# The feed-forward residual read from the transposed copy on TensorE, and side stages in other slots

**Profiler page.** One profiled execution on the slowest core, in us unless ns is written; L12 is line 12 of the kernel. 1 busy time (PEld: TensorE's weight loads), 2 busy tenths in 40 slices (PEclk: granted clock), 3 DMA queues, 4 the chain that ended last, 5 costly groups with the idle time before them and its releaser, 6 DMA issues. The chain is left out here.

```text
span 6069.0 us, 72804 instructions
## 1 busy us (share of the span) xinstructions
PE 5334.4 (88%) x17664; PEld 3041.6 (50%) x17664; DVE 4956.8 (82%) x6467; ACT 3842.3 (63%) x6494; POOL 4421.3 (73%) x3005
## 2 busy tenths in 40 slices
PE   5799999999999999999999999999999998749991
PEld 2355555545555555555555545555555555436660
DVE  5899899999989999998998999999999998612226
ACT  5577777777776767776776777777667766411114
POOL 3678777877887777778877887877777777524446
PEclk7899999999999999999999999999999999869995
DMA  7877777776666766766666666666666666305556
GB/s 231 287 259 243 232 235 241 241 232 230 233 233 230 237 227 229 242 233 233 233 224 231 233 226 224 229 225 228 227 221 225 233 231 219 122 28 125 119 119 229
DMA packets 486082, 1316.53 MB, mean 217 GB/s; under 512 B 54687, under 2 KB 194976, under 8 KB 485552
## 3 DMA queue, kind: packets, MB, share of 16 engines
q1 hardware_dynamic: 441424, 1242.65, 61.4%
q0 software_dynamic: 30720, 34.17, 3.1%
q10 hardware_dynamic: 13408, 34.08, 1.5%
HBM read 1189.94 MB, written 138.02 MB: 219 GB/s over the span
## 5 line engine op out<-in xcount | busy, mean ns | idle before, releaser
L543 POOL TENSOR_TENSOR st<-st,C_rows 128x1024 f32<-128x1024 f32 x1024 | 2448.5, 2402 | 423.6 <-DVE st L1155 422.6
L1155 DVE TENSOR_TENSOR_SCAN st<-dA,drive 128x1024 f32<-128x1024 f32 x1024 | 2335.8, 2281 | 182.2 <-PE y L939 114.0
L939 PE MATMUL y<-st,ident 128*128 128x512 f32 x4096 | 1918.4, 603 | 66.4 <-POOL st L543 64.0
L761 ACT ACTIVATE dA<-delta,a_neg 128x511 f32<-128x511 f32 x2048 | 1372.6, 713 | 529.5 <-DVE st L1155 500.3
L1128 DVE TENSOR_TENSOR drive<-du,B_rows 128x1024 f32<-128x1024 f32 x1024 | 1260.2, 1231 | 149.0 <-DMA B_rows<-bc_rows 57.0
L939 PEld LDWEIGHTS y<-st,ident 128*128 128x128 f32 x4096 | 772.6, 194 | 985.8 <-issue 810.2
L908 PE MATMUL pre_bank<-e_abs,in_w 128*128 128x512 f32 x1024 | 507.0, 624 | 86.9 <-ACT e_abs L698 38.3
L1039 PE MATMUL post_bank<-d_w,gT 128*128 128x256 f32 x2048 | 469.3, 380 | 17.7 <-issue 17.0
L1039 PEld LDWEIGHTS post_bank<-d_w,gT 128*128 128x128 f32 x2048 | 388.0, 190 | 114.7 <-issue 65.0
L1456 POOL DMA_INDIRECT token_rows<-O,dest_i x128 | 197.7, 1545 | 306.9 <-DVE O L1503 222.8
L633 POOL DMA_INDIRECT expert_in<-tb,idx x256 | 266.6, 1041 | 156.6 <-issue 78.0
(11 more groups left out here) (214 smaller groups left out, 8301.9 us busy)
## 6 DMA issues: line engine op xcount, KB each, us to landing
B_rows<-bc_rows SPq DMA_DIRECT2D x1024, 512.0 KB, 3.9
C_rows<-bc_rows SPq DMA_DIRECT2D x1024, 512.0 KB, 5.0
expert_in<-zeros ACTq DMA_DIRECT2D x22, 768.0 KB, 6.2
X<-expert_in SPq DMA_DIRECT2D x32, 528.0 KB, 4.9
xin<-in_x SPq DMA_DIRECT2D x32, 512.0 KB, 6.4
xn_rows<-xin SPq DMA_DIRECT2D x32, 512.0 KB, 5.0
token_rows<-zeros SPq DMA_DIRECT2D x32, 512.0 KB, 8.0
h<-xn_rows SPq DMA_DIRECT2D x32, 512.0 KB, 6.5
```

The source lines that it names most:

```text
L543: pool.tensor_tensor(tile[:, :, :], tile[:, :, :], bc[1][k % ROWS[1]][:, :, :], ALU.mult)\
L761: return act.activation(dA[k % 2][:, j, 1:L], delta[par][:, c, 1:L], ACT.Exp, scale=a_neg[:, c, n:n + 1])
L939: last = pe.matmul(Y[:, :], ident[:, :], st[k % RING][:, j, :], start=False, stop=pair == CU - 1 and j == 1)
L1155: dve.tensor_tensor_scan(st[k % RING][:, :, :].rearrange("p a l -> p (a l)"), dA[k % 2][:, :, :].rearrange("p a l -> p (a l)"), DR[:, :, : ...
```

**Timings so far.**

| What | Value |
|---|---|
| Time, median of 3 runs | 6074.16 us (6073.33 to 6074.33) |
| Profiled execution, its own time | 6070.74 us |
| Its span in the profile | 6069.0 us |
| TensorE busy | 5334.4 us (88%) |
| VectorE busy | 4956.8 us (82%) |
| GpSimd busy | 4421.3 us (73%) |
| ScalarE busy | 3842.3 us (63%) |

**Reference program.**

```python
hs = hs * _layernorm(h, lni_g, lni_b) @ fl_w.T + fl_b
h2 = _layernorm(hs + h, ln1_g, ln1_b)
f = jax.nn.gelu(h2 @ d1_w.T + d1_b, approximate=False) @ d2_w.T + d2_b
return _layernorm(f + h2, ln2_g, ln2_b)
...
x = x + _layernorm(attn(_layernorm(x)))
x = x + _layernorm(moe(_layernorm(x)))
```

**Change tried.** The token-major scale and bias (`s_g`, `s_b`) on GpSimd are gone. The residual comes from the transposed scaled copy `F`, which each `d2` sum reads as stationary operand against the identity, right after its first matmul. The bias `d2_b` is folded once into `b1f`, and what that would add to the feed-forward's input is taken out of `d1_b` (a small product on TensorE at the start). ScalarE waits for the `d2` sums before it overwrites `F`. Most lists `at` have new numbers.

```diff
         rows = {n: sb(f"row_{n}", [P, D]) for n in
-                (..., "ln1_g", "ln2_g", "ln2_b", "w_g")}
-        d2_row = sb("d2_row", [P, D])
+                (..., "ln2_g", "ln2_b", "w_g")}
+        d2_b = sb("d2_b", [P, KD])
...
# SyncE
             def pre(b, par):
-                at = iter((0, 32, 33, 85, 90, 90))
+                at = iter((0, 56, 71, 73, 95, 95))
             def post(b, par, more):
-                at = iter((1, 68))
+                at = iter((5, 67))
             def late(b):
-                at = iter((35, 52))
+                at = iter((41, 59))
# GpSimd
             def pre(b, par):
-                at = iter((12, 13, 76, 80, 85, 90))
+                at = iter((9, 11, 76, 76, 84, 93))
             def post(b, par, more):
-                at = iter((18, 27, 31, 38, 38, 38, 42, 54, 54, 54, 61, 73))
+                at = iter((10, 28, 32, 35, 39, 45, 51, 52, 56, 62, 62, 73))
             def late(b):
-                at = iter((9, 9, 21, 23, 26, 29, 31, 43, 44, 44, 44, 45, 45, 50, 51))
-                yield next(at)
-                pool.wait_ge(*post_pe.at("sT", b))
-                times("s_g", s, rows["ln1_g"], late_pool)
-                yield next(at)
-                pool.wait_ge(*late_pool.at("s_g", b))
-                plus("s_b", s, d2_row, late_pool)
+                at = iter((26, 30, 32, 33, 34, 46, 47, 47, 47, 50, 50, 50, 50))
# ScalarE
             def pre(b, par):
-                at = iter((6, 17, 17, 21, 21, 27, 39, 41, 44, 44, 46, 49, 50, 57, 61, 62, 69, 69, 70, 73, 73, 80, 82, 95))
+                at = iter((5, 13, 13, 25, 25, 32, 38, 44, 46, 46, 51, 52, 58, 60, 60, 62, 65, 65, 67, 67, 67, 68, 80, 95))
             def post(b, par, more):
-                at = iter((19, 24, 30, 32, 36, 40, 42, 55, 64, 74, 76, 85, 95, 95, 95))
+                at = iter((16, 27, 35, 38, 42, 43, 46, 54, 66, 73, 75, 85, 92, 92, 92))
...
                 act.wait_ge(*post_pe.at("hT", b))
+                act.wait_ge(*late_pe.at("d2_3", b - 1))
             def late(b):
-                at = iter((26, 30, 31, 32, 34, 40))
+                at = iter((28, 34, 34, 38, 39, 43))
# TensorE
             def pre(b, par):
-                at = iter((17, 19, 26, 32, 42, 43, 46, 47, 47, 48, 48, 54, 63, 63))
+                at = iter((22, 26, 29, 36, 44, 45, 51, 51, 51, 53, 57, 59, 60, 60))
...
                 if isinstance(b, int) and b == 0:
                     pe.wait_ge(post_weights_in, 16 * len(POST_IN))
+                    for j in range(KF):
+                        for c in range(KD):
+                            last = pe.matmul(PB[0][:, j:j + 1], d1_w[:, c, j * P:(j + 1) * P], d2_b[:, c:c + 1],
+                                             start=c == 0, stop=c == KD - 1)
+                    last.then_inc(setup_pe, 1)
+                    pe.wait_ge(setup_dve, 3)
             def post(b, par, more):
-                at = iter((2, 3, 9, 10, 24, 26, 26, 29, 31, 43, 48, 55, 57, 64, 65, 67, 79, 80, 84, 84, 89, 89, 92, 92, 92))
+                at = iter((7, 7, 7, 7, 29, 29, 29, 38, 38, 49, 53, 56, 56, 67, 69, 69, 78, 80, 80, 80, 82, 86, 88, 95, 95))
             def late(b):
-                at = iter((2, 11, 11, 11, 16, 16, 16, 16, 34, 35, 41))
+                at = iter((0, 10, 10, 16, 16, 16, 17, 18, 39, 41, 46))
...
                         for c in range(half * KF // 2, (half + 1) * KF // 2):
                             last = pe.matmul(PB[tile // 2][:, (tile % 2) * D:(tile % 2 + 1) * D],
                                              gT[:, c, tile * P:(tile + 1) * P], d2_w[:, c, :],
-                                             start=c == 0, stop=False)
-                    if tile == 0:
-                        pe.wait_ge(*late_pool.at("s_b", b))
-                    last = pe.matmul(tiles_in(PB)[tile], ident[:, :], s[:, tile, :], start=False, stop=True)
+                                             start=c == 0, stop=c == KF - 1)
+                            if c == 0:
+                                for k in range(KD):
+                                    pe.matmul(PB[tile // 2][:, (tile % 2) * D + k * P:(tile % 2) * D + (k + 1) * P],
+                                              F[:, k, tile * P:(tile + 1) * P], ident[:, :], start=False, stop=False)
# VectorE
             def pre(b, par):
-                at = iter((27, 31, 34, 35, 39, 40, 40, 42, 95, 95, 95))
+                at = iter((30, 31, 36, 39, 40, 41, 43, 45, 95, 95, 95))
             def gates(b, par):
-                at = iter((33, 56, 75))
+                at = iter((29, 51, 75))
...
                     dve.wait_ge(post_weights_in, 16 * len(POST_IN))
-                    dve.tensor_tensor(d2_row[:, :], d2_row[:, :], s[:, 0, :], ALU.add).then_inc(setup_dve, 1)
+                    dve.tensor_tensor(b1f[:, :], b1f[:, :], d2_b[:, :], ALU.add).then_inc(setup_dve, 1)
+                    dve.wait_ge(setup_pe, 1)
+                    dve.tensor_tensor(d1_b[:, :], d1_b[:, :], PB[0][:, 0:KF], ALU.subtract).then_inc(setup_dve, 1)
             def post(b, par, more):
-                at = iter((0, 11, 14, 30, 36, 37, 44, 46, 54, 61, 71, 72))
+                at = iter((0, 9, 11, 32, 34, 37, 49, 49, 52, 60, 71, 71))
             def late(b):
-                at = iter((21, 21, 22, 23, 23, 23, 38, 38, 38, 38, 43, 43))
+                at = iter((23, 23, 25, 26, 27, 28, 41, 41, 42, 42, 45, 45))
```

More of the change, by code:

```diff
@@ L166, in attention_phase @@
         rows = {n: sb(f"row_{n}", [P, D]) for n in
-                ("q_b", "pr_b", "fl_b", "ln0_g", "ln0_b", "lni_g", "lni_b", "ln1_g", "ln2_g", "ln2_b", "w_g")}
-        d2_row = sb("d2_row", [P, D])
+                ("q_b", "pr_b", "fl_b", "ln0_g", "ln0_b", "lni_g", "lni_b", "ln2_g", "ln2_b", "w_g")}
+        d2_b = sb("d2_b", [P, KD])
         tri = sb("tri", [P, P], BF16)
@@ L254, in attention_phase @@
         setup_act = sem("setup_act")
+        setup_pe = sem("setup_pe")
         x_loaded = sem("x_loaded")
@@ L298, in attention_phase @@
                                              "G_v", "G_r", "k_v", "k_r", "h_fl", "t_li", "s_m", "s_v", "s_r", "s_shift"])
-        late_pool = Steps(sem("late_pool"), ["s_g", "s_b", "f_v", "f_r", "o_m", "o_v", "o_r", "o_shift", "x1", "n_m", "n_v", "n_r", "n_shift"])
+        late_pool = Steps(sem("late_pool"), ["f_v", "f_r", "o_m", "o_v", "o_r", "o_shift", "x1", "n_m", "n_v", "n_r", "n_shift"])
         sp_sent = Steps(sem("sp_sent"), ["sent"])
@@ L315, in attention_phase @@
         POST_IN += vectors(((k_b, "k_b"), (g0f, "ln0_g"), (b0f, "ln0_b"), (g1f, "ln1_g"),
-                            (b1f, "ln1_b"), (d1_b, "d1_b")))
+                            (b1f, "ln1_b"), (d1_b, "d1_b"), (d2_b, "d2_b")))
         POST_IN += [(rows[n][:, :], t[n].partition_broadcast(P)) for n in rows]
-        POST_IN += [(d2_row[:, :], t["d2_b"].partition_broadcast(P)), (s[:, 0, :], t["ln1_b"].partition_broadcast(P))]
         SLOTS = 3
@@ L550, in scan @@
                 times_c(NU - 1)
-                if isinstance(b, int) and b == 0:
-                    pool.wait_ge(setup_dve, 2)
                 if isinstance(b, int) and b == 1:
@@ L776, in scan @@
                     act.wait_ge(post_weights_in, 16 * len(POST_IN))
+                    act.wait_ge(setup_dve, 3)
             def post(b, par, more):
-                at = iter((19, 24, 30, 32, 36, 40, 42, 55, 64, 74, 76, 85, 95, 95, 95))
+                at = iter((16, 27, 35, 38, 42, 43, 46, 54, 66, 73, 75, 85, 92, 92, 92))
                 yield next(at)
```

**Estimate beforehand.** The prediction took VectorE and TensorE together to pace every sequence. A net 1.7 us a sequence times 31, about 53 us, less some 5 us of new set-up, gave 6025 us, range 5940 to 6110.

**Effect.** The edit saved 1.8% of the run time.

The kernel takes 5965.37 us after the change (median of 4 runs, 5959.68 to 5970.71), against 6074.24 us before (median of 4): ratio 0.9816, 95% interval 0.9802 to 0.9830, so 1.8% or 109 us faster. Forecast were 6025 us.

The account below looks back on a forecast made before the run.

Parts of the forecast that it names:

- VectorE, with TensorE, paces a sequence: Steady stretch: VectorE is busy 1189.56 and TensorE 1203.67 of 1306.00 us, so both pace each sequence of about 163 us.
- GpSimd's relief counts little by itself: Two GpSimd passes removed, 4.7 us a sequence; GpSimd has about a fifth free, so little of that counts.
- the residual on TensorE is an even trade: On TensorE, 8 records of 256 columns (2.4 us a sequence) become 16 of 128 columns (2.2 us).
- two waits of VectorE would shrink because of the places: Recurrence waiting for ring room (3.3 us a sequence) and feed-forward statistics waiting for their last matmul (1.85 us) should shorten.
- Of 5.2 us in those two waits I expect about 1.7 us to be gained net: Per sequence, VectorE's two waits ended by TensorE yield 1.7 of 5.2 us, since moved stages open waits elsewhere.
- slower would come from the start of each sequence: Last feed-forward matmuls one unit later, Gelus before the first decay: starts about 2 us later, 6135 us; slower had chance 0.22.

**Why the prediction had the cause right and the size wrong.**

**What made the kernel faster.** The new places, as a set. With all new places and the old residual the kernel took 5959.6 us (ratio 0.981), with the new residual in the old places 6065.4 us (0.999); the full change took 5965.4 us (0.982). VectorE does the same work in the steady stretch, 2379 and 2380 us over 16 sequences, and its idle time there fell from 233 to 176 us, 3.6 us a sequence, which over some 31 sequences is the 109 us.

**That VectorE, with TensorE, paces a sequence, and GpSimd's relief counts little by itself:** right. Taking two GpSimd passes of 4.7 us a sequence away without moving anything gave 10 us in all; putting them back into the new places cost nothing (5959.6 against 5965.4 us).

**That the residual on TensorE is an even trade:** right, 2.5 us a sequence for 2.4.

**That two waits of VectorE would shrink because of the places:** right in both, in part by another way than the one forecast. Over 16 sequences the recurrence's wait for TensorE's sum fell from 54.0 to 9.0 us. The forecast laid all of it to the matmuls of the gated keys, which stood 2.64 us for scaled weights ahead of that sum; some 32 us stood behind these, and they are gone where that chain of pieces alone is moved in the kernel before (6050.3 us, 25 us gained). Of the other 22 us, 6.5 are one stall; the rest stood two units earlier, 1.02 us a sequence behind two matmul pieces of `pre`. They stayed in that run and went with the whole set, and no run moved those pieces alone. The wait of the feed-forward statistics for the last `d2` matmul fell from 29.8 us to nothing.

Pieces moved back in the changed kernel show that such waits are paid in full: the statistics two slots earlier cost 133 us, with 4.5 us a sequence of new waits; the gated keys' chain in its old slots cost 146 us, with a wait of 6.2 us, less 1.8 by which the wait for the decay is shorter (139 and 136 us over 31 sequences). Both waits are longer than those of the kernel before, so these runs do not divide the gain between the two. The Trainium skill, "PSUM — Partial Sum Buffer", section "Engine vs sequencer instructions", says that the queues of ScalarE, VectorE and GpSimd are strictly first in, first out; these runs agree, since a piece two slots too early held up the recurrence behind it for the full 3.5 us.

**The step that failed: "Of 5.2 us in those two waits I expect about 1.7 us to be gained net".** The net was 3.6 us a sequence, so the gain was 109 us where some 48 were forecast (1.7 times 31, less 5 for set-up). What the forecast took off for waits that open elsewhere, 3.5 us, was about right: they are 3.2 (the decay from 10.0 to 43.6 us, the statistics of the sum `s` 12.2, a gate 6.0). The two waits gave 4.7 us a sequence (54.0 + 29.8 - 9.0 over 16) of 5.2. What the sum put at nothing is a third wait, of VectorE for the rows of B: 1.6 us a sequence (25.8 us over 16, 0.8 after). 4.7 + 1.6 - 3.2, 3.0 before rounding, is most of the measured 3.6; the rest are small waits and gaps. The row of the wait for the sum was thus too short a price for that place: the wait for B ends just ahead of the scan that waits for the sum, and hides a part of it. With the new residual alone, in the old places, the wait for B fell from 25.8 to 8.8 us, that for the sum rose from 54.0 to 69.9, and the kernel gained 10 us. What ended the wait for B is not shown. SyncE, which issues those loads, stood 5.3 us a sequence ahead of them for the scatters to land, and its list moved that wait from slot 52 to 59; but with the gated keys' chain alone moved, VectorE's wait for B was gone too (2.1 us) while SyncE stood there as before (80.0 against 85.3 us). The list of SyncE was not moved by itself.

**That slower would come from the start of each sequence:** the first scan of each sequence in the steady stretch of the changed kernel follows its predecessor on VectorE without a wait, so this did not happen.

**What stays open.** How much each list is worth cannot be said, since parts of the set lose: the chain of the gated keys alone gained 25 us, the lists of the late stage alone cost 397 us, late and post together 701 us, pre and gates 831 us. The stages share PSUM banks and in-order streams, and a list that moves without the others meets a bank or an operand that is not ready. Other splits were not tried.

**What to carry to other kernels.**

In a pipeline where each engine carries side stages in its stream, take the idle time of the pacing engine for a fixed amount of its work, and read each of its waits back to the piece that stands ahead of the releaser in the releaser's stream, SyncE's included; the sum of those waits, less what the moved pieces will wait for, is the size of the change; in this kernel relief of an engine that was not the limit was worth a tenth of it. Waits at neighbouring instructions are added up first, since one hides a part of the other. Places in different streams are one set: here a single piece two slots early cost more than all new places gained, and each half of the lists cost more than 10%.

**What the runs showed of the hardware that was not expected.**

The product of `q` with `w_g` on VectorE, both in SBUF, takes 0.42 us a tile before and 1.1 to 1.4 us for the first tile in 15 of 16 sequences after, though it is the same instruction. In those 15 it starts during a GpSimd product; first VectorE, then GpSimd (start, length):

```profile
2994.18 1.40 DVE L1190 CUSTOM_DVE_ANT_0 gT<-gT,row_w_g 128x256 f32<-128x256 f32 x1
```

```profile
2992.90 2.38 POOL L543 TENSOR_TENSOR st<-st,C_rows 128x1024 f32<-128x1024 f32 x1
```

GpSimd's product ends at 2995.28 us and the long instruction at 2995.58. In all 15 it ends 0.3 us after the product, so it seems to stand until GpSimd is done. In the one sequence where no product of GpSimd was running, only a scatter, it took 0.40 us, and so it was before, beside GpSimd's scatters:

```profile
2673.47 0.40 DVE L1190 CUSTOM_DVE_ANT_0 gT<-gT,row_w_g 128x256 f32<-128x256 f32 x1
```

It costs 12.1 us over 16 sequences (35.3 against 23.2 us) and is counted as busy, so no wait shows it. The Trainium skill, "SBUF — State Buffer", section "SBUF: two separate sides", says that a VectorE instruction with two SBUF inputs and a GpSimd instruction that reads SBUF share a port pair as an exclusive lock; the two traces agree with that, but no run here moved this instruction alone.
